# Attention and feed-forward on one core: score pairs grouped in fours per step, and one PSUM bank moved from VectorE to ScalarE

**Profiler page.** One profiled execution on the slowest core, in us unless ns is written; L12 is line 12 of the kernel. 1 busy time (PEld: TensorE's weight loads), 2 busy tenths in 40 slices (PEclk: granted clock), 3 DMA queues, 4 the chain that ended last, 5 costly groups with the idle time before them and its releaser, 6 DMA issues.

```text
span 1389.0 us, 26047 instructions
## 1 busy us (share of the span) xinstructions
PE 1250.6 (90%) x6656; PEld 653.0 (47%) x6656; DVE 927.0 (67%) x1870; ACT 864.2 (62%) x1574; POOL 560.5 (40%) x644
## 2 busy tenths in 40 slices
PE   4698999999998989898989898989898987899998
PEld 3343444444444444444434343444443334688887
DVE  6657767676776667676766767666676754466664
ACT  3166757575756666666666666666666666466664
POOL 4353626263636263636353535362615012222221
PEclk9589989898999899999998989898988998999999
DMA  4717474646474747464655565646464622122221
GB/s 136 137 35 127 90 140 95 132 93 139 92 145 99 132 99 132 104 127 120 111 135 94 131 100 124 105 118 112 103 97 107 128 85 78 61 91 91 70 81 61
DMA packets 75408, 147.76 MB, mean 106 GB/s; under 512 B 15984, under 2 KB 19568, under 8 KB 73328
## 3 DMA queue, kind: packets, MB, share of 16 engines
q1 hardware_dynamic: 70080, 145.27, 49.0%
q10 hardware_dynamic: 5296, 2.11, 0.6%
HBM read 53.49 MB, written 42.47 MB: 69 GB/s over the span
## 4 chain that ended last, share of the span: by engine, by line
PE 64%; SPq 10%; DMA 10%; DVE 6%; ACT 4%; issue 3%; ACTq 2%; POOL 1%; DVEq 0%; POOLq 0%
PE a_bank L1043 16%; PE pv_ps L1054 14%; SPq L339 8%; PE a_bank L992 6%; DMA stacks<-parts 5%; PE d_bank L1020 4%; PE a_bank L1000 4%; PE d_bank L1033 3%; PE a_bank L1112 3%; DVE neg_max L776 3%; DMA stacks<-m_both 3%; PE pv_ps L1133 2%; PE d_bank L1133 2%; PE a_bank L981 2%; ACT probs L652 2%
## 5 line engine op out<-in xcount | busy, mean ns | idle before, releaser
L776 DVE TENSOR_REDUCE neg_max<-d_bank 128x1 f32<-128x512 f32 x1024 | 667.7, 684 | 298.9 <-PE d_bank L1033 294.9
L652 ACT ACTIVATE probs<-a_bank 128x512 f32<-128x512 f32 x1024 | 567.4, 602 | 320.7 <-PE a_bank L1043 285.3
L1033 PE MATMUL d_bank<-stacks 48*128 48x512 f32 x1024 | 447.6, 503 | 47.6 <-DMA stacks<-parts 47.0
L1043 PE MATMUL a_bank<-stacks 50*128 50x512 f32 x1024 | 438.8, 488 | 34.0 <-ACT probs L652 19.4
L1043 PEld LDWEIGHTS a_bank<-stacks 50*128 50x128 f32 x1024 | 185.0, 196 | 379.9 <-ACT probs L652 251.4
L1054 PE MATMUL pv_ps<-probs,v_ones 128*32 128x512 f32 x2048 | 295.2, 651 | 1.0 <-ACT probs L652 1.0
L1033 PEld LDWEIGHTS d_bank<-stacks 48*128 48x128 f32 x1024 | 189.5, 199 | 62.8 <-issue 49.9
L499 POOL CAST ln_parts_k<-ln_k 128x512 fp32r<-128x512 f32 x30 | 17.6, 612 | 287.5 <-PE a_bank L1000 287.5
L522 POOL TENSOR_TENSOR ctx_raw<-ctx_raw,inv_sum 128x512 f32<-128x512 f32 x32 | 40.2, 1275 | 122.8 <-DMA inv_sum<-inv_scratch 122.8
L711 ACT ACTIVATE stacks<-a_bank,b_col 128x512 fp32r<-128x512 f32 x48 | 33.1, 689 | 68.6 <-PE a_bank L1117 68.4
L1054 PEld LDWEIGHTS pv_ps<-probs,v_ones 128*32 128x32 f32 x2048 | 41.4, 110 | 70.6 <-issue 41.5
(11 more groups left out here) (117 smaller groups left out, 1652.4 us busy)
## 6 DMA issues: line engine op xcount, KB each, us to landing
stacks<-parts SPq DMA_DIRECT2D x384, 128.0 KB, 4.8
ctx_scratch<-pv_sb SPq DMA_DIRECT2D x64, 256.0 KB
kv_in<-in_ctx_dram SPq DMA_DIRECT2D x16, 512.0 KB, 5.6
x_in<-in_x_dram SPq DMA_DIRECT2D x16, 512.0 KB, 8.0
q_scratch<-ln_q SPq DMA_DIRECT2D x16, 512.0 KB, 5.7
ctx_raw<-ctx_scratch SPq DMA_DIRECT2D x32, 256.0 KB
inv_sum<-inv_scratch SPq DMA_DIRECT2D x32, 256.0 KB
q_res<-q_scratch SPq DMA_DIRECT2D x16, 512.0 KB, 5.0
```

The costliest lines, as they stand in the source:

```text
L652: act.activation(probs[:, s % 2, j, :], a_tile("sc", b, s, j)[:, :], ACT.Exp, scale=SCALE).then_inc(a_taken, 1)
L776: dve.tensor_reduce(neg_max[:, g % 2, column(j ^ 1, c):column(j ^ 1, c) + 1], d_tile("mx", b, q, j)[:, :], AX_X, ALU.max, negate=True).the ...
L1033: pe.matmul(ps[:, :], q_rows[:, c * P:(c + 1) * P], k_rows, start=True, stop=True).then_inc(d_made, 1)
L1043: pe.matmul(ps[:, :], k_rows[:, c * P:(c + 1) * P], q_rows, start=True, stop=True).then_inc(a_made, 1)
```

**Starting point.**

| what | value |
|---|---|
| time, median of 3 runs | 1392.0 us (1386.57 to 1393.46) |
| the profiled execution's own time | 1390.82 us |
| its span in the trace | 1389.0 us |
| TensorE busy (matmul) | 1250.6 us, 90% of the span |
| VectorE busy | 927.0 us, 67% |
| ScalarE busy | 864.2 us, 62% |
| GpSimd busy | 560.5 us, 40% |
| row maxima on VectorE, mean of one | 684 ns, 1024 times |
| exponentials on ScalarE, mean of one | 602 ns, 1024 times |
| mean granted TensorE clock | 0.929 of full speed |

**Computes.**

```python
q  = layer_norm(zt_prev + pos, ln_q_g, ln_q_b)      # x, as tokens x channels
kv = layer_norm(za + pos, ln_kv_g, ln_kv_b)         # ctx_2048
Q, K, V = split(q @ Wq), split(kv @ Wk), split(kv @ Wv)        # 16 heads of 16
attn = einsum('bhqd,bhkd->bhqk', Q, K) / math.sqrt(DH)
ctx  = einsum('bhqk,bhkd->bhqd', softmax(attn, axis=-1), V)
r = ctx @ Wo + q
h = layer_norm(r, ffn_ln_g, ffn_ln_b)
out = gelu(h @ W1 + b1, approximate=False) @ W2 + b2 + r       # 256 -> 512 -> 256
```

**Modification.** In each step the four score pairs now come in one run; `prob_value` follows the fourth pair instead of the third, and all other tiles follow behind that, several in one place where the table lists several. The places move: the query and key projections of the next batch go from steps 2 to 4 to steps 3 to 6 (order k0, k1, q0, q1 instead of k0, q0, k1, q1), and the maxima's transposes go behind the fourth pair of their step. ScalarE's ring has four banks instead of three and VectorE's three instead of four. The load of the raw context moves ahead of the store of q in the DMA queue, and VectorE's token statistics are regrouped. The feed-forward part uses the same banks under other numbers.

```diff
--- before.py
+++ after.py
@@ -61,16 +61,22 @@
 
 
 
-    A_AT = {(0, 0): ("t_out", 1, "k", 0), (0, 1): ("v", 0, 2), (0, 2): ("t_out", 1, "k", 1), (0, 3): ("v", 0, 3),
-            (1, 1): ("t_out", 1, "q", 0), (1, 3): ("t_out", 1, "q", 1),
-            (2, 3): ("proj", 1, "k", 0), (3, 3): ("proj", 1, "q", 0),
-            (4, 1): ("proj", 1, "k", 1), (4, 3): ("proj", 1, "q", 1),
-            (6, 1): ("t_in", 2, "k", 0), (6, 3): ("t_in", 2, "k", 1),
-            (7, 1): ("t_in", 2, "q", 0), (7, 3): ("t_in", 2, "q", 1),
-            (14, 3): ("v", 1, 0), (15, 3): ("v", 1, 1)}
-    D_AT = {(1, 1): ("max", 0, 1), (5, 1): ("max", 0, 2), (9, 1): ("max", 0, 3), (13, 1): ("max", 1, 0),
-            (10, 3): ("wo", -1, 0), (12, 1): ("wo", -1, 1), (14, 3): None, (15, 3): None}
-    A_BANKS, D_BANKS = 3, 4
+
+    A_AT = {(0, 3): [("v", 0, 2), ("v", 0, 3)],
+            (1, 3): [("t_out", 1, "k", 0), ("t_out", 1, "k", 1)],
+            (2, 3): [("t_out", 1, "q", 0), ("t_out", 1, "q", 1)],
+            (3, 3): [("proj", 1, "k", 0)], (4, 3): [("proj", 1, "k", 1)],
+            (5, 3): [("proj", 1, "q", 0)], (6, 3): [("proj", 1, "q", 1)],
+            (7, 3): [("t_in", 2, "k", 0), ("t_in", 2, "k", 1)],
+            (8, 3): [("t_in", 2, "q", 0), ("t_in", 2, "q", 1)],
+            (14, 3): [("v", 1, 0)], (15, 3): [("v", 1, 1)]}
+    D_AT = {(1, 3): [("max", 0, 1)], (5, 3): [("max", 0, 2)], (9, 3): [("max", 0, 3)], (13, 3): [("max", 1, 0)],
+            (10, 3): [("wo", -1, 0), None], (12, 3): [("wo", -1, 1), None]}
+
+    def context_after(s):
+        return 3
+
+    A_BANKS, D_BANKS = 4, 3
     A_START = [("t_in", 0, n, half) for n in "kq" for half in range(2)]
     A_START += [("t_out", 0, n, t) for n in "kq" for t in range(CT)]
     A_START += [("proj", 0, n, t) for t in range(CT) for n in "kq"]
@@ -93,24 +99,20 @@
         for s in range(STEPS):
             for j in range(HG):
                 a_order.append(("sc", b, s, j))
-                if (s, j) in A_AT and b + A_AT[s, j][1] < B:
-                    kind, off, *rest = A_AT[s, j]
-                    a_order.append((kind, b + off, *rest))
+                for kind, off, *rest in A_AT.get((s, j), ()):
+                    if b + off < B:
+                        a_order.append((kind, b + off, *rest))
                 nb, nq = lead(b, s)
                 if nb < B:
                     d_order.append(("mx", nb, nq, j))
-                if (s, j) not in D_AT:
-                    continue
-                if D_AT[s, j] is None:
-                    d_order.append(None)
-                elif b + D_AT[s, j][1] < 0:
-                    d_order.append(None)
-                elif b + D_AT[s, j][1] < B:
-                    kind, off, *rest = D_AT[s, j]
-                    while b == B - 1 and kind == "wo" and len(d_order) % D_BANKS != D_BANKS - 1:
+                for tile in D_AT.get((s, j), ()):
+                    if tile is None or b + tile[1] < 0:
                         d_order.append(None)
-                    d_order.append((kind, b + off, *rest))
-        a_order.append(None)
+                    elif b + tile[1] < B:
+                        kind, off, *rest = tile
+                        while b == B - 1 and kind == "wo" and len(d_order) % D_BANKS != D_BANKS - 1:
+                            d_order.append(None)
+                        d_order.append((kind, b + off, *rest))
     for t in range(CT):
         while len(d_order) % D_BANKS != D_BANKS - 1:
             d_order.append(None)
@@ -279,7 +281,7 @@
         h_hi, h_lo = stacks[:, 0, 0], stacks[:, 0, 1]
         act_hi = [stacks[:, 1 + i].rearrange("p k i n -> p (k i) n") for i in range(2)]
         act_lo = [stacks[:, 3].rearrange("p k i n -> p (k i) n"), parts[:, 0:2].rearrange("p a t n -> p (a t) n")]
-        up_ps, down_ps, t_ps = a_bank + d_bank[0:1], [pv_ps, d_bank[3]], d_bank[1:3]
+        up_ps, down_ps, t_ps = a_bank, [pv_ps, d_bank[2]], d_bank[0:2]
 
         r_loaded = [sem("r_loaded0"), sem("r_loaded1")]
         f_tr_in = sem("f_tr_in")
@@ -404,10 +406,11 @@
                     fill_stack(b, NG - 1)
                     if not first:
                         store_pv(b - 1, NG - 1)
+                    if not first:
+                        load_ctx(b - 1)
                     if not last:
                         spill_q(b + 1)
                     if not first:
-                        load_ctx(b - 1)
                         spread_inverse(b - 1)
                     store_pv(b, 0)
                     if not last:
@@ -671,9 +674,9 @@
                     for s in range(STEPS):
                         for j in range(HG):
                             exp(b, s, j)
-                            if (s, j) in A_AT and A_AT[s, j][1] < left:
-                                kind, off, *rest = A_AT[s, j]
-                                TAKE[kind](b + off, *rest)
+                            for kind, off, *rest in A_AT.get((s, j), ()):
+                                if off < left:
+                                    TAKE[kind](b + off, *rest)
                         if s % KC == 0 and s:
                             take_pv(b, s // KC - 1)
                         if s == 0 and not zero(b):
@@ -809,9 +812,10 @@
                                       ).then_inc(d_taken, 1)
 
                 TAKE = {"max": take_max, "wo": add_q}
-                STATS = {(7, 0): ("k", 0), (7, 2): ("k", 1), (7, 3): ("k", 2), (8, 0): ("k", 3),
-                         (8, 2): ("q", 0), (8, 3): ("q", 1), (9, 0): ("q", 2), (9, 2): ("q", 3)}
-                MEANS = {(8, 1): "k", (9, 3): "q"}
+                STATS = {(8, 1): (("k", 0), ("k", 1)), (8, 3): (("k", 2), ("k", 3)),
+                         (9, 1): (("q", 0), ("q", 1)), (9, 3): (("q", 2), ("q", 3))}
+                MEANS = {(9, 0): "k", (10, 1): "q"}
+                INVERT = (4, 3)
 
                 def batch(b, left=3):
                     for s in range(STEPS):
@@ -819,17 +823,17 @@
                         for j in range(HG):
                             if nb < left:
                                 row_max(b + nb, nq, j)
-                            if (s, j) in D_AT and D_AT[s, j] is not None:
-                                kind, off, *rest = D_AT[s, j]
+                            for kind, off, *rest in (tile for tile in D_AT.get((s, j), ()) if tile):
                                 if off < left and not (zero(b) and off < 0):
                                     TAKE[kind](b + off, *rest)
                             if nq % KC == KC - 1 and j == HG - 1 and nb < left:
                                 split_max(b + nb, nq // KC)
-                            if left > 2 and (s, j) in STATS:
-                                token_stats(b + 2, *STATS[s, j])
+                            if left > 2:
+                                for stats in STATS.get((s, j), ()):
+                                    token_stats(b + 2, *stats)
                             if left > 2 and (s, j) in MEANS:
                                 mean_var(b + 2, MEANS[s, j])
-                            if (s, j) == (4, 3) and not zero(b):
+                            if (s, j) == INVERT and not zero(b):
                                 invert_sums(b - 1)
 
                 for n in "kq":
@@ -1062,16 +1066,15 @@
                             scores(b, s, j)
                             if nb < left:
                                 max_scores(b + nb, nq, j)
-                            if j == 2:
+                            if j == context_after(s):
                                 if s:
                                     prob_value(b, s - 1)
                                 elif not zero(b):
                                     prob_value(b - 1, STEPS - 1)
-                            if (s, j) in A_AT and A_AT[s, j][1] < left:
-                                kind, off, *rest = A_AT[s, j]
-                                MAKE_A[kind](b + off, *rest)
-                            if (s, j) in D_AT and D_AT[s, j] is not None:
-                                kind, off, *rest = D_AT[s, j]
+                            for kind, off, *rest in A_AT.get((s, j), ()):
+                                if off < left:
+                                    MAKE_A[kind](b + off, *rest)
+                            for kind, off, *rest in (tile for tile in D_AT.get((s, j), ()) if tile):
                                 if off < left and not (zero(b) and off < 0):
                                     MAKE_D[kind](b + off, *rest)
                         if is_last(b) and s == 12:
```

**Effect.** Change in run time: +2.7%.

The changed kernel takes 1428.0 us (median of 4 runs, 1420.98 to 1433.67) beside 1390.9 us for the kernel before: ratio 1.0268, 95% interval 1.0214 to 1.0321, so it is slower by 37 us.

A forecast was written before the change was run, and what follows sets the result against it. TensorE's order was taken to bound the attention part. Packing -0.3, ScalarE's fourth bank -0.7, stack wait +1.2 and statistics +0.3 gave +0.5 us in each of 14 batches, 7 us: 1398 us, range 1355 to 1432.

The forecast's parts named there:

- TensorE's order is the limit: Attention part, some 1,100 of the 1392 us: TensorE's order has few holes and the other engines wait for it.
- packing alone gains almost nothing: Run of four pairs: about 1.73 us with the VectorE bank hold, against about 1.75 before; estimated gain 0.3 us a batch.
- ScalarE's fourth bank: Score pairs: the extra bank removes TensorE waits worth 11.2 us in 8.7 batches, partly counted already; 0.7 us a batch less.
- VectorE's later statistics: Token statistics on VectorE come later in the batch and add about 0.3 us a batch.
- The projections end two steps later: Next batch's last projection before step 9: two steps later, leaving about 7.8 us for its stack.
- The copies then take about 8 us: Stack copies before step 9, inverse sums loaded earlier: about 8 us, so the wait becomes some 4.3 us, 1.2 more.
- The sum holds for 14 equal batches: Whole attention part: +0.5 us in each of 14 batches, 7 us in all.
- VectorE frees its banks soon enough and the copies come in time: Strongest way to the other side: runs take 1.45 us, 2 us of waiting go, some 3 us a batch; faster given 0.36.

**Why the prediction had the direction right and the size too small.**

The forecast was 1398 us, with some 0.5 us more in each of 14 batches; the kernel took 1428.0 us. The main cause: the query and key projections of the next batch (the next sequence) were moved from ending in step 4 of a batch's 16 steps to ending in step 6. GpSimd splits them and DMA copies them into the stack, from which the score pairs of the next batch are made. The stack lands 13.3 us after the last projection, while TensorE now reaches step 9, with the first pair that reads it, after 8.0 us. The wait for it grew from 2.74 to 5.38 us a batch (47.0 to 93.4 us in all), and the kernel from 1390.9 to 1428.0 us. Putting the projections back to steps 3 and 4 in the changed kernel, with its runs of four pairs, banks, DMA order and statistics kept, gave 1372.2 us; moving them to steps 3 to 6 in the kernel before, with nothing else of the change (one transpose made room), gave 1449.3 us.

Point by point:

- *TensorE's order is the limit, and packing alone gains almost nothing, as the fourth maximum tile has to wait for a VectorE bank.* Right for the length of a run of four pairs, forecast at 1.73 us and measured at 1.75 us. The forecast of everything except the stack wait was 0.7 us less a batch (0.3 for packing, 0.7 for ScalarE's fourth bank, against 0.3 more for VectorE's later statistics); the batch without the wait went from 66.44 to 65.86 us, 0.6 us less. That agreement is largely luck. In a run the third and fourth pair follow at 0.24 us, not 0.34, and the hold of the fourth, which waits for a VectorE bank, is 0.50 us, not 0.28. With four banks for ScalarE and three for VectorE alone in the kernel before, the batch without the wait fell by 1.45 us, about twice the 0.7 us forecast, so the rest of the change seems to have cost some 0.9 us a batch where the forecast put it at nothing (an estimate from one execution of each kernel). With the context product put back behind the third pair, where the hold is hidden, the changed kernel took 1403.6 us and the batch without the wait 63.05 us.
- *The projections end two steps later and leave about 7.8 us before step 9.* Right: 7.96 us.
- *The copies then take about 8 us, so the wait is 4.3 us, 1.2 us more.* This is the term that was mis-sized: the wait measured 5.38 us, 2.63 us more. Three slips add up. The copies take 9.35 us from their first issue (668.17) to landing (677.52), not 8; the 4.1 us for split and issue ahead of them, where 4.9 were assumed, make up for part of that. The prediction's own terms, 4.9 us for split and issue, 8 us of copies and 7.8 us until step 9, make a wait of 4.9 + 8 - 7.8 = 5.1 us and not the 4.3 us that it wrote. And the wait of before was taken from one batch with 3.12 us, where the mean is 2.74 us. The copies did become shorter (12.35 us before, from 644.88 to 657.23), but not by the new DMA order alone, as the prediction's reason (the inverse softmax sums are loaded earlier) might suggest: with the projections alone moved, and the DMA order of before, the copies took 9.28 us as well. There the transfers of the inverse sums are issued 12 us ahead of the copies and in the kernel before 3 us ahead; that these are what slowed the copies was not tested.
- *The sum holds for 14 equal batches.* Not for the last two: there the wait is 6.51 and 8.77 us, against 2.80 and 2.72 us before. Over the middle batches the period, from one such wait's end to the next, grew by 2.06 us instead of the 0.5 us forecast.
- *VectorE frees its banks soon enough and the copies come in time, about 1350 us,* the way in which it would have become faster. Neither happened: the hold of 0.50 us stayed in the runs, and the copies came 5.38 us late. What did go are the waits of TensorE for ScalarE's banks and for the split maxima of VectorE (19.4 and 15.4 us); with the projections put back early the changed order and banks took 1372.2 us, 1.4% less than the kernel before (ratio 0.9815 to 0.9897).

The clock adds to what a wait costs, and not always equally, but it explains little of the difference between the two kernels. Two stretches of 13.7 us of the kernel after that begin as such a wait ends, the granted clock being the third column from the right, as a share of full speed (busy times of PE, PEld, DVE, ACT and POOL stand before it, DMA share and GB/s behind it):

```profile
321.40:335.10 13.70, 12.97 (x62) 5.87 (x62) 11.33 (x28) 7.02 (x14) 10.02 (x16) 0.85 0.84 179
892.40:906.10 13.70, 13.57 (x54) 5.97 (x54) 9.72 (x26) 5.81 (x11) 9.92 (x16) 0.64 0.69 165
```

And from its timeline of TensorE one step with an output projection behind it at each level of the clock:

```profile
610.24 0.79 PE L1047 MATMUL a_bank<-stacks 50*128 50x512 f32 x1
...
612.65 1.93 PE L1058 MATMUL pv_ps<-probs,v_ones 128*32 128x512 f32 x8
614.51 2.15 PE L1024 MATMUL d_bank<-ctx_parts,w_split_o 128*128 128x512 f32 x6
...
619.47 0.50 PE L1047 MATMUL a_bank<-stacks 50*128 50x512 f32 x1
...
621.22 1.06 PE L1058 MATMUL pv_ps<-probs,v_ones 128*32 128x512 f32 x8
622.22 1.65 PE L1024 MATMUL d_bank<-ctx_parts,w_split_o 128*128 128x512 f32 x6
```

The two waits were 5.37 and 5.35 us long, but the clock was back earlier behind the first (0.85 granted in the mean) than behind the second (0.64), and the batches that begin with these two waits' ends took 69.94 and 71.64 us. At the lower level of 1.2 GHz run and product take 4.27 us (610.24 to 614.51), at 2.4 GHz 2.75 us (619.47 to 622.22). The Trainium skill, in "TensorE: Matmul & The Clock Gate", Part 1, says that "the default state is throttled, and activity releases the throttle". This trace agrees as far as the lower level stands behind TensorE's waits and is left after a stretch of work: the granted clock was 1.00 in the 5.38 us ahead of the wait that ended at 605.76 and 0.65 in the wait. But the step up to 614.51 still ran at the lower level, 0.50.

The two traces bound the clock's part in the 37 us. In the 15 us behind a stack wait the granted clock was 0.69 before and 0.71 after in the mean of the middle batches, so the short wait of before is followed by the lower level no less than the long one. From the first stack wait behind the program's start to the last, the clock's records have the lower level for 132 us before and 177 us after; 8 and 48 us of that lie in the waits themselves, which leaves 124 and 129 us of work at the lower level. An estimate from the step above, 4.9 us x (1 - 2.75/4.27), makes some 2 us of it. And one execution of the kernel after, with a granted clock of 0.933 in the mean where the profiled one of the kernel before had 0.929, still took 1420.98 us. No run changes the clock alone.

**What to carry to other kernels.**

When tiles are moved in an in-order schedule, compare for each product two times: from its last instruction to its landing, through every copy, split and DMA, and from that instruction to the first reader in the consumer's own order. Here moving the producer two steps cost 3.9% by itself, and every gain elsewhere between producer and reader (a fourth bank, a shorter run) came back in part as a longer wait at the same place: with the banks alone changed, 1.45 us off the rest of a batch and 1.33 us more wait. A hold on a buffer may hardly show in a view of waits (here 2.0 us in all); look at the idle time of the weight loads ahead of the matmul (here 102.8 us that ended with VectorE's row maxima) and at the start-to-start times.

**What the runs showed that was not expected.**

In a run of four pairs of 48 and 50 rows the second starts 0.34 us after the first, the third and fourth 0.24 us after the one before (651.26, 651.50, 651.74); a matmul of another shape starts 0.43 us after a pair. The copies of a stack took 12.35 us in the kernel before and 9.28 us when nothing but the projections ahead of them came two steps later. And waits of the same length (5.37 and 5.35 us) gave batches of 69.94 and 71.64 us, by how long the granted clock stayed at its lower level behind them.
